# Layer 2's rows by 32x32 turns on VectorE and a pass through DRAM

### Which function is being tuned?

```python
# x: 4096 x 256, adj: 4096 x 4096, W1 and W2: 512 x 256, all f32
def graph_conv(feats, adj, W, b):
    agg = adj @ feats
    return relu(concatenate([feats, agg], -1) @ W + b)
h = graph_conv(x, adj, W1, b1)
out = relu(graph_conv(h, adj, W2, b2) + h)
result = layernorm(x + out)        # over the 256 features of a row, eps 1e-5
...
```

### Which lines change?

In layer 2's loop PE's `turn` is taken out. VectorE turns each 32x32 square of `act_t` in place of it (two instructions of 128x512 a block, behind chunk 2). SyncE's queue stores the turned squares to a new DRAM tensor `pre_norm` so that they lie there as rows of 256: four stores of 128 KB a block, each from 32 partitions in runs of 32 f32 (128 bytes), 4,096 runs a block. One load of 512 KB, in runs of 1 KB, brings them back as `row_in`. VectorE and ScalarE read `row_in` where they read the PSUM tile `back` before. The places in the order of the work move with it: the stores are issued behind the load of chunk 8, the load behind that of chunk 12, statistics and normalization go from chunk 9 to 10 and from 11 to 12, the store of the result from chunk 13 to 15. PE no longer waits for `norm_ready` at a block's end. The last block keeps PE's transposes.

```diff
-    TURN_AT = 4
-    NORM_READY_AT = TURN_AT + RING + 1
-    NORM_AT = NORM_READY_AT + 2
+    QUAD = 32
+    TURN_AT = 1
+    SPREAD_AT = 8
+    GATHER_AT = 12
+    NORM_READY_AT = 10
+    NORM_AT = 12
+    OUT_AT = CHUNKS - 1
...
+        squares = sb("squares", [P, HALVES, BLOCK])
+        row_in = sb("row_in", [P, TILES, D])
...
+            def spread_squares(b):
+                sp.wait_ge(squares_ready, HALVES * (b + 1))
+                for i in range(P // QUAD):
+                    at = pre_norm[b].rearrange("(g r) (f i c) -> i r f g c", r=QUAD, f=HALVES, c=QUAD)
+                    sp.dma_start(at[i],
+                                 squares[i * QUAD:(i + 1) * QUAD].rearrange("r f (g c) -> r f g c", c=QUAD)
+                                 ).then_inc(spread_stored, 16)
+
+            def gather_rows(b):
+                sp.wait_ge(spread_stored, 16 * (P // QUAD) * (b + 1))
+                sp.dma_start(row_in[:], pre_norm[b].rearrange("(t p) d -> p t d", p=P)
+                             ).then_inc(row_landed, 16)
...
-                    if c == CHUNKS - 3 and layer == 1 and not first:
+                    if c == SPREAD_AT and layer == 1 and not first:
+                        spread_squares(b - 1)
+                    if c == GATHER_AT and layer == 1 and not first:
+                        gather_rows(b - 1)
+                    if c == OUT_AT and layer == 1 and not first:
                         store_rows(b - 1)
...
+            def turn_squares(b):
+                for half in range(HALVES):
+                    dve.wait_ge(resid_ready, HALVES * b + half + 1)
+                    nc.vector.transpose(squares[:, half, :],
+                                        act_t[:, half, :]).then_inc(squares_ready, 1)
...
             def normalize(b):
+                dve.wait_ge(row_landed, 16 * (b + 1))
                 for j in range(TILES):
-                    if j % PAIR == 0:
-                        dve.wait_ge(turned, 2 * b + j // PAIR + 1)
-                    nc.vector.bn_stats(stats[:, j, :], back[:, j, :]).then_inc(stats_ready, 1)
+                    nc.vector.bn_stats(stats[:, j, :], row_in[:, j, :]).then_inc(stats_ready, 1)
...
+                    if layer == 1 and not first and c == TURN_AT + 1:
+                        turn_squares(b - 1)
...
                 if layer == 1 and not first:
+                    dve.wait_ge(spread_stored, 16 * (P // QUAD) * b)
                     dve.wait_ge(out_stored[0], 16 * b)
...
-            def turn(b):
-                for half in range(HALVES):
-                    pe.wait_ge(resid_ready, HALVES * b + half + 1)
-                    for j in range(TILES):
-                        last = nc.tensor.transpose(back[:, j, half * P:(half + 1) * P],
-                                                   act_t[:, half, j * P:(j + 1) * P], identity[:])
-                        if half == HALVES - 1 and j % PAIR == PAIR - 1:
-                            last.then_inc(turned, 1)
...
-                    if layer == 1 and not first and c == TURN_AT:
-                        turn(b - 1)
...
-                if layer == 1 and not first:
-                    pe.wait_ge(norm_ready[0], b)
-                    pe.wait_ge(norm_ready[1], b)
```

More of the change, by code:

```diff
@@ L14, with graph_resnorm_kernel @@
 EPS = 1e-5
-def graph_resnorm_kernel(nc, adj_t, x_t, x_rows, w1, w2, b1, b2, ident, h_t, out):
+def graph_resnorm_kernel(nc, adj_t, x_t, x_rows, w1, w2, b1, b2, ident, h_t, pre_norm, out):
     BLOCKS, CHUNKS = adj_t.shape[:2]
@@ L147, in graph_resnorm_kernel @@
         tile_norm_ready = [sem(f"tile_norm_ready{j}") for j in range(TILES)]
+        squares_ready = sem("squares_ready")
+        spread_stored = sem("spread_stored")
+        row_landed = sem("row_landed")
         turned = sem("turned")
@@ L369, in normalize @@
                     at = slice(PAIR + j, PAIR + j + 1)
-                    last = nc.scalar.activation(norm[1][:, j, :], back[:, PAIR + j, :],
+                    last = nc.scalar.activation(norm[1][:, j, :], row_in[:, PAIR + j, :],
                                                 ACT.Identity, bias=shift[:, at], scale=rstd[:, at])
@@ L422, in _ @@
                 split_block(1, b)
+            act.wait_ge(out_stored[0], 16 * LAST)
             act.wait_ge(shift_ready, LAST + 1)
@@ L516, in stats_piece @@
                 at = slice(piece * PAIR, (piece + 1) * PAIR)
-                dve.wait_ge(turned, 2 * LAST + piece + 1)
+                dve.wait_ge(turned, piece + 1)
                 for j in range(piece * PAIR, (piece + 1) * PAIR):
@@ L565, in normalize @@
                 for j in range(PAIR):
-                    last = nc.vector.tensor_scalar(norm[0][:, j, :], back[:, j, :],
+                    last = nc.vector.tensor_scalar(norm[0][:, j, :], row_in[:, j, :],
                                                    mean[:, j:j + 1], rstd[:, j:j + 1],
@@ L630, in _ @@
             shift_piece(1)
+            dve.wait_ge(out_stored[1], 16 * LAST)
             normalize_tile(2)
@@ L861 @@
     h_t = nc.dram_tensor("h_t", arrays["x_t"].shape, F32).ap()
+    pre_norm = nc.dram_tensor("pre_norm", (blocks - 1, BLOCK, d), F32).ap()
     out = nc.dram_tensor("out", (blocks, 2, P, BLOCK // P // 2, d), F32, kind="ExternalOutput").ap()
-    graph_resnorm_kernel(nc, h_t=h_t, out=out, **ins)
+    graph_resnorm_kernel(nc, h_t=h_t, pre_norm=pre_norm, out=out, **ins)
     got = run_bass_kernel_spmd(nc, [arrays], core_ids=[0]).results[0]["out"]
```

### What does the profiler show before the change?

One profiled execution on the slowest core, in us unless ns is written; L12 is line 12 of the kernel. 1 busy time (PEld: TensorE's weight loads), 2 busy tenths in 40 slices (PEclk: granted clock), 3 DMA queues, 4 the chain that ended last, 5 costly groups with the idle time before them and its releaser, 6 DMA issues.

```text
span 803.9 us, 10350 instructions
## 1 busy us (share of the span) xinstructions
PE 796.7 (99%) x3647; PEld 664.0 (83%) x3647; DVE 420.1 (52%) x473; ACT 343.4 (43%) x365; POOL 8.8 (1%) x14
## 2 busy tenths in 40 slices
PE   9999999999999999999999999999999999999997
PEld 7888888888888888888888888888888888888886
DVE  7854444445444444544545456464554645456563
ACT  6744444344443444443445334343434434334341
POOL 0000000000000000000000000000000000000000
PEclk9999999999999999999999999999999999999999
DMA  9964645546546464465556566566666656666650
GB/s 338 398 222 161 225 164 187 179 157 220 171 157 214 151 212 170 166 216 172 199 168 223 185 244 215 195 237 207 252 218 226 227 189 237 217 238 232 217 175 27
DMA packets 49697, 164.95 MB, mean 205 GB/s; under 512 B 5776, under 2 KB 7440, under 8 KB 49680
## 3 DMA queue, kind: packets, MB, share of 16 engines
q1 hardware_dynamic: 49104, 164.19, 58.7%
q10 hardware_dynamic: 576, 0.52, 0.2%
HBM read 156.31 MB, written 8.39 MB: 205 GB/s over the span
## 4 chain that ended last, share of the span: by engine, by line
PE 99%; DVE 0%; issue 0%; POOLq 0%; POOL 0%; ACT 0%
PE acc L652 30%; PE acc L653 30%; PE acc L654 30%; PE lin L653 2%; PE lin L652 2%; PE lin L654 2%; PE rows L654 1%; PE rows L653 1%; PE rows L652 1%; PE back L756 1%; PE back L668 0%; PE acc L673 0%; POOLq L54 0%; DVE stats L519 0%; POOL rstd L644 0%
## 5 line engine op out<-in xcount | busy, mean ns | idle before, releaser
L434 DVE TENSOR_TENSOR chunk_lo<-raw,chunk_hi 128x1024 fp32r<-128x1024 f32 (+1 forms) x260 | 313.0, 1208 | 306.6 <-ACT chunk_hi L287 305.3
L287 ACT ACTIVATE chunk_hi<-raw 128x1024 fp32r<-128x1024 f32 x252 | 267.3, 1061 | 406.9 <-PE acc L654 397.7
L652 PE MATMUL acc<-chunk_hi,z_hi 128*128 128x512 f32 (+1 forms) x520 | 201.3, 387 | 0.0
L654 PE MATMUL acc<-chunk_hi,z_lo 128*128 128x512 f32 (+1 forms) x520 | 200.6, 386 | 0.0
L653 PE MATMUL acc<-chunk_lo,z_hi 128*128 128x512 f32 (+1 forms) x520 | 200.6, 386 | 0.0
L652 PE MATMUL acc<-chunk_hi,x_hi 128*128 128x512 f32 x510 | 198.6, 390 | 0.1
L653 PE MATMUL acc<-chunk_lo,x_hi 128*128 128x512 f32 x510 | 198.5, 389 | 0.0
L654 PE MATMUL acc<-chunk_hi,x_lo 128*128 128x512 f32 x510 | 198.4, 389 | 0.0
L654 PEld LDWEIGHTS acc<-chunk_hi,z_lo 128*128 128x128 f32 x520 | 97.7, 188 | 19.7
L653 PEld LDWEIGHTS acc<-chunk_lo,z_hi 128*128 128x128 f32 x520 | 97.7, 188 | 19.4
L652 PEld LDWEIGHTS acc<-chunk_hi,z_hi 128*128 128x128 f32 x520 | 97.7, 188 | 19.4
(11 more groups left out here) (76 smaller groups left out, 368.8 us busy)
## 6 DMA issues: line engine op xcount, KB each, us to landing
raw<-adj_t SPq DMA_DIRECT2D x252, 512.0 KB, 3.4
feat_raw<-x_t SPq DMA_DIRECT2D x8, 512.0 KB, 5.0
h_t<-act_t SPq DMA_DIRECT2D x8, 512.0 KB, 3.7
feat_raw<-h_t SPq DMA_DIRECT2D x8, 512.0 KB, 6.2
res_h<-h_t SPq DMA_DIRECT2D x8, 512.0 KB, 4.5
res_x<-x_t SPq DMA_DIRECT2D x8, 512.0 KB, 5.8
out<-norm SPq DMA_DIRECT2D x14, 256.0 KB, 2.1
x_raw<-x_rows SPq DMA_DIRECT2D x12, 256.0 KB, 7.0
```

The source lines that it names most:

```text
L287: nc.scalar.activation(chunk_hi[c % RING][:], raw[c % RING][:], ACT.Copy).then_inc(hi_ready, 1)
L434: return nc.vector.tensor_tensor(out=out_lo, in0=src, in1=hi.bitcast(F32), op=ALU.subtract)
L652: nc.tensor.matmul(dst, sh, mh, start=start, stop=False, skip_group_check=resumed)
L654: return nc.tensor.matmul(dst, sl, mh, start=False, stop=stop, skip_group_check=resumed)
```

### How fast was the old version?

| | |
|---|---|
| time, median of 3 runs | 805.91 us (805.79 to 805.93) |
| the profiled execution's own time | 805.75 us |
| its span in the profile | 803.9 us |
| PE busy | 796.7 us (99%) |
| DVE busy | 420.1 us (52%) |
| ACT busy | 343.4 us (43%) |
| DMA, mean over the span | 205 GB/s |
| granted TensorE clock | 0.998 of full speed |

### What was expected?

PE was taken to bound the kernel. Removing the turn gives back 6.2 us (799.7 us if nothing else moves); PE's waits for late rows add 36 us, making 836 us, range 799 to 872.

### Did it help?

The edit hardly moved the run time (-0.2%).

The changed kernel takes 804.02 us (median of 12 runs, 802.17 to 808.21); the kernel before takes 805.88 us (12 runs, 805.59 to 806.99). The ratio is 0.998 (95% interval 0.9972 to 0.9989): 1.9 us or 0.2% faster, where 30 us slower was forecast. The profiled execution took 803.54 us, with a span of 801.7 us. Single times of the changed kernel spread over 6 us, those of before over 1.4 us.

What follows compares the result with a forecast made beforehand.

Steps and rivals of the forecast that it cites:

- The turn is worth 0.89 us a block: PE in layer 2's loop: removing the transposes gives back 0.89 us a block, 6.2 us over 7 blocks.
- VectorE's turns cost nothing: VectorE in layer 2's loop: its two turns a block fit into its idle time between chunks, priced at nothing.
- The queue decides: SyncE's queue: added stores delay the rows and so chunk 11's low part; PE waits 5.2 us a block, 36 us in all.
- The stores take 10.5 us a block: SyncE's queue: four stores in 128-byte runs, priced at a quarter of today's mean packet cost, 10.5 us a block.
- the right bounds: Stores of a block: 1.5 us by bytes alone, 39 us at the mean cost of today's packets (154 ns).
- The slack for the stores is 5.3 us: SyncE's queue from chunk 4's low part: rows due by 19.2 us, other transfers 12.0, landing 1.9, leaving 5.3 us.
- packets under 20 ns: Strongest rival, on SyncE's queue: small packets this cheap let the stores fit the slack, giving 799.7 us; faster overall 0.27.

### Why was the prediction wrong: the wait was foreseen, its size was not?

The measured outcome, 804.02 us against 805.88, has two parts. Taking the transposes off PE gives back 6.3 us: with nothing in their place the kernel took 799.55 us against 805.83. Of that, 4.5 us are lost again, because the rows come back from DRAM too late for their place in VectorE's order. Behind the rows VectorE still has to normalize and to form the low part of chunk 11 (`chunk_lo`, the remainder that PE needs next), and PE waits for that low part. With the statistics and the normalization alone moved one chunk later, and every transfer kept, the kernel took 799.54 us. This wait, 0.5 to 0.6 us a block on average, is the main cause of the small gain.

- *The turn is worth 0.89 us a block, 6.2 us in all, read from ScalarE's pace across it (3.61 us) and beside it (2.72 us).* Right: a block took 47.13 us before, 46.24 without the turn. The busy time of the transposes, 7.2 us on PE in the trace of before, would have said too much, since part of it overlaps with their neighbours.
- *VectorE's turns cost nothing.* Right for PE: they take 0.69 us each, and the kernel that keeps them but normalizes a chunk later loses nothing. They do push chunk 3's low part back, and with it the load of chunk 7: it is issued 1.0 us ahead of the end of chunk 4's low part, 1.9 us before the change.
- *The queue decides, and late rows show as PE waiting for chunk 11's low part.* Right, down to the instruction. With each store issued twice PE's wait grew from about 0.5 to 3.6 us a block.
- *The stores take 10.5 us a block, about a quarter of the mean packet's cost for each run of 128 bytes.* This is the step that failed. (A quarter of the 39 us that mean packets would take is 9.8; 10.5 us are 41 ns for each run.) A packet of 128 bytes took 12.8 ns, and the stores 3.3 us of the 16 engines. With 10.5 us PE would have waited 5.2 us a block, 36 us in all; it lost about a tenth of that. The prediction had the right bounds (1.5 us by bytes alone, 39 us at the mean packet's price) and chose a point between them that no row supported. The packet records of the kernel before could have supported one: 46 ns (median) for 1 KB and 84 ns for 2 KB lie on a straight line that gives an estimate of 13 ns for 128 bytes.
- *The slack for the stores is 5.3 us: the rows must land 19.2 us after the end of chunk 4's low part (its terms give 19.3), and without the stores they land after 13.9 (12.0 for the other transfers, 1.9 for landing).* Too generous at both ends. PE needed chunk 11's low part 24.3 us after that point, not 24.9. From the first statistics to that low part VectorE took 6.4 us, not 5.6, since it also forms `feat_lo` there, the remainder of another operand, 1.2 us, which the sum left out. So the rows had to land by 17.9 us. With 3.3 us for the stores the sum puts their landing at 17.2, still in time; they landed after 17.5 to 19.0 us in the seven blocks. In one block, whose rows landed after 18.6 us, the DMA engines were busy for 18.0 of the 18.1 us up to the last packet of the rows, and 215 of their packets, 2.5 us, aren't in the sum: they belong to the load of chunk 7, issued 1.0 us before the count begins and landed 2.4 us after it, and to that of chunk 13, issued 2.2 us behind the load of the rows. From the last packet to the landing it was 0.5 us, not 1.9; so 12.1, 3.3, 2.5, 0.1 of idle time and 0.5 make up the landing there. In the other blocks the engines were idle for up to 0.9 us of this time. SyncE's 4.45 to 5.20 us of issuing the four stores may have a part in that; it wasn't tried by itself.

The two errors pull in opposite ways. The prediction itself named packets under 20 ns as the way to 799.7 us; the packets were that cheap, and the time still was 4.3 us above it, because the slack was smaller than counted. That 804.0 us lies inside the stated 799 to 872 us is due to the width of that range.

The Trainium skill's page "DMA: Bandwidth & Descriptors" (section "Why small descriptors are slow (HBM only)") states a fixed overhead of about 3 cycles per packet on this chip, beside beats of 32 bytes. For 128 bytes that is an estimate of 128/32 + 3 = 7 cycles, 8.2 ns if that bus runs at the 850 MHz that the page gives for the fabric. The trace has 13 ns, nearer to this than to 41, and the measurement decides.

Short packets are still dear by the byte: 128 bytes in 13 ns are 9.8 GB/s for an engine, 4 KB in 159 ns are 25.8. With the same bytes stored in runs of 4 KB the kernel took 800.19 us, so 3.8 of the 4.5 us hang on the short runs (on their packets or on the longer time that SyncE needs to issue them); but the later place in the order gets back all of it, and keeps the short runs.

### What carries over to other kernels?

Work taken off the bounding engine pays by its pace there. What it puts on a queue costs only when its result is late. So write down the last moment at which the result is needed, with everything that the consumer still does behind it, count everything that is already in the queue or joins it, and place the consumer behind that moment with slack to spare. Here one chunk of delay in the consumer's order, with no transfer made faster, turned 1.9 us of gain into 6.3. Don't price short packets by a share of a long one's: take the times of two other sizes from a trace, and draw the line through them.

### What did the runs show of the hardware?

- Short packets: 13 ns for 128 bytes, 27 ns for 512 bytes, 46 ns for 1 KB, 84 ns for 2 KB, 159 ns for 4 KB (medians of the packet records of the changed kernel). A line of 8 ns and 27 bytes a ns goes through all five. Issuing a store of 1,024 runs held SyncE for 0.60 to 0.76 us, but the third of the four in each block for 2.0 to 2.7 us; with runs of 4 KB (32 a store) it was 0.31 to 0.67 us.
- With all 16 engines busy on packets of 1 KB and 4 KB the queue moved 379 to 411 GB/s in windows of 3 us, above the 348 GB/s that bytes over busy share give for the whole span of the kernel before.
- A wait of PE can cost more than its length. In the changed kernel PE stood idle for up to 0.92 us, and the granted clock stayed at 1.00 behind it. With each store issued twice it stood idle for 2.9 to 4.2 us in each of seven blocks; behind that the clock fell to the lower of its two levels, 1.2 GHz, and matmuls started 0.43 us apart in place of 0.23, for 3 us or more. That cost 1.8 us a block on top of the wait. The Trainium skill's page "TensorE: Matmul & The Clock Gate" (section "Why this matters for your kernels") advises against long gaps between bursts of matmuls; the trace agrees.
